# First and last attention turns, and the second layer's selection, restaged in a two-layer FP32R kernel on one core

**Trace summary.** How to read it: one execution, slowest core, us unless ns; L and a number is a source line. 1 busy time by engine, 2 the same in 40 slices (tenths; PEclk the granted TensorE clock), 3 DMA queues, 4 the chain that set the end, 5 groups by cost and what they waited for, 6 DMA issues and landing times.

```text
span 955.6 us, 13458 instructions
## 1 busy us (share of the span) xinstructions
PE 869.1 (91%) x5382; PEld 728.4 (76%) x5382; DVE 677.4 (71%) x814; ACT 357.9 (37%) x673; POOL 12.4 (1%) x15
## 2 busy tenths in 40 slices
PE   2979999997979999999979999999995799896997
PEld 2869989897867887888868888888784444685996
DVE  5788989989828997888876886444443574775764
ACT  5456676575443212122121212222221110674553
POOL 1100000000000000000000000000001000000000
PEclk9999999999979999999999999999997799897999
DMA  7002012020516001010010101006426504521000
GB/s 272 23 1 79 23 62 62 24 78 2 171 45 237 33 0 33 1 34 16 16 34 1 51 0 56 1 0 253 169 106 253 231 1 163 233 89 45 1 0 22
DMA packets 23760, 69.77 MB, mean 73 GB/s; under 512 B 2848, under 2 KB 11424, under 8 KB 21152
## 3 DMA queue, kind: packets, MB, share of 16 engines
q1 hardware_dynamic: 23232, 67.52, 19.3%
q0 software_dynamic: 480, 1.57, 0.4%
HBM read 55.98 MB, written 13.11 MB: 72 GB/s over the span
## 4 chain that ended last, share of the span: by engine, by line
PE 78%; DVE 12%; ACT 4%; issue 3%; DMA 3%; POOL 0%; SPq 0%; DVEq 0%; ACTq 0%
PE PS L730 24%; PE PS L748 11%; PE PS L858 6%; PE PS L582 6%; PE PS L943 5%; PE PS L611 4%; PE PS L796 4%; PE PS L668 3%; PE PS L955 2%; PE PS L906 2%; PE PS L634 2%; PE PS L625 2%; PE PS L651 1%; DMA h_dram<-h_tile 1%; DVE rowsum L1421 1%
## 5 line engine op out<-in xcount | busy, mean ns | idle before, releaser
L730 PE MATMUL PS<-ys,wtabA 128*128 (+1 forms) x576 | 136.9, 394 | 7.0 <-DVE wtabA L1361 5.1
L730 PEld LDWEIGHTS PS<-ys,wtabA 128*128 128x128 f32 x576 | 109.5, 191 | 30.9 <-issue 7.1
L582 PE MATMUL PS<-xs,w_sb 128*128 128x256 f32 x768 | 98.2, 291 | 24.2 <-DVE xs L1373 17.3
L582 PEld LDWEIGHTS PS<-xs,w_sb 128*128 128x128 f32 x768 | 96.7, 200 | 25.6 <-issue 25.6
L1107 ACT ACTIVATE sg<-PS 128x512 f32<-128x512 f32 x44 | 26.3, 599 | 213.4 <-PE PS L730 213.4
L730 PE MATMUL PS<-ys,wtabB 128*128 (+1 forms) x384 | 89.7, 389 | 0.0
L730 PEld LDWEIGHTS PS<-ys,wtabB 128*128 128x128 f32 x384 | 72.1, 188 | 15.0
L1486 DVE TENSOR_TENSOR hf<-sg,PS 128x512 f32<-128x512 f32 x44 | 30.2, 685 | 64.2 <-ACT sg L1107 36.1
L748 PE MATMUL PS<-hs,wtabA 128*128 128x512 f32 x288 | 69.2, 389 | 0.0
L748 PEld LDWEIGHTS PS<-hs,wtabA 128*128 128x128 f32 x288 | 54.1, 188 | 11.2
L1278 DVE TENSOR_SCALAR spare<-bit,lut_diff,lut_sb 128x1536 int32<-128x1536 int32 x55 | 58.4, 1081 | 0.0
(11 more groups left out here) (204 smaller groups left out, 1427.4 us busy)
## 6 DMA issues: line engine op xcount, KB each, us to landing
idx_raw<-in_idx SPq DMA_DIRECT2D x22, 384.0 KB, 3.2
w_raw<-in_w SPq DMA_DIRECT2D x5, 1024.0 KB, 7.1
xr<-in_xT SPq DMA_DIRECT2D x8, 512.0 KB, 4.0
y_dram<-yc SPq DMA_DIRECT2D x8, 512.0 KB, 3.6
y_raw<-y_dram SPq DMA_DIRECT2D x4, 1024.0 KB, 7.6
x<-in_xT SPq DMA_DIRECT2D x1, 4096.0 KB, 15.8
wq_sb<-in_wq SPq DMA_DIRECT2D x2, 2048.0 KB, 7.5
h_dram<-h_tile SPq DMA_DIRECT2D x16, 256.0 KB, 2.0
```

The source lines that it names most:

```text
L582: mm = nc.tensor.matmul(out, w_sb[w][a][:, k, e * P:(e + 1) * P], xs[b][:, k, :], start=(n == 0), stop=(n == 3 * KD - 1))
L730: mm = nc.tensor.matmul(PS[:, 4 + 2 * p + q, :], w[a][:, q * D + k * P:q * D + (k + 1) * P], ys[b][:, k, bass.ds(c * CF, CF)], start=(n == ...
```

**Timings so far.**

| | before |
|---|---|
| median of 3 runs | 955.1 us (951.97 to 955.92) |
| profiled execution, its own time | 957.43 us |
| its span | 955.6 us |
| TensorE busy | 869.1 us (91%) |
| VectorE busy | 677.4 us (71%) |
| ScalarE busy | 357.9 us (37%) |
| mean granted TensorE clock | 0.966 of full speed |
| 24 to 48 us: TensorE, VectorE busy | 22.21, 17.63 us of 24 |
| 72 to 240 us (turns): TensorE, VectorE, ScalarE busy | 159.08, 150.44, 109.00 us of 168 |
| 300 to 660 us (FFN, first linear tiles): TensorE, VectorE busy | 352.75, 271.76 us of 360 |
| a unit's largest operation on VectorE (128x1536) | 1.08 us |
| gate or up product, 24 of 128x512 in the chain | 5.76 us |
| one qkv tile in the chain | 3.44 us |
| key copy, one of 16 for each turn, on ScalarE | 0.36 us |

**Computes.**

```python
x = x + L0_ffn(L0_cond(x))                     # attention, then FFN with w = lut[idx], INTER = 1376
h = einsum('btd,od->bto', x, W) + delta        # delta: rank-16 adapter of the sequence
scores = einsum('btd,d->bt', h, w_router)
_, idx = top_k(scores, 8); idx = sort(idx)
sel = h[b, idx].reshape(256, 512)
q, k, v = rms_norm(sel) @ (wq, wk, wv) + bias  # 16 query heads, 8 key/value heads of 128
q, k = rope(q, idx), rope(k, idx)
x1 = sel + causal_attention(q, k, v) @ wo      # over all 256 picked tokens
processed = x1 + mlp(rms_norm(x1))
gate = sigmoid(scores[b, idx])
out = x + h.at[b, idx].set(gate * processed + (1 - gate) * sel)
```

**Modification.** Three places are restaged; what is computed stays. (1) The loads of the first attention: the key weights come in four slices and the first x in two, then the query and value weights in halves, the indices and the output weights last; each slice is split into high and low as it lands and multiplied as it is ready. VectorE copies half of turn 0's keys. Three table units, not ten, are done before the first turn, and the units in turns and steps are dealt out anew (70 units at the end of the turns, not 76; the last table ends one step earlier). (2) In the last turns one half of an output projection moves behind the transposes of turn 6, and the FFN products of steps 0, 1 and 2 stand between the last turn's transposes, attention and output projection; some tiles of these steps get buffers of their own. (3) The ranking, gather, transposes and norm of the second layer go in two halves of 16 sequences: the first half among linear tiles 8 to 15, the second among the qkv tiles of the first half; the second attention's first two score groups stand before the last v tiles. The diff is cut to its core.

```diff
+        PARTS = [(1, 0, 1), (1, 1, 2), (1, 2, 3), (1, 3, 4), (0, 0, 2), (0, 2, 4), (2, 0, 2), (2, 2, 4), (3, 0, 4)]
...
-        IN_TURNS = GROUPS[0][1] + 1
-        BLOCK_STEPS = 5
-        UNITS_FIRST = 10
-        UNITS_TURN = [9] + [8, 11] * (IN_TURNS - 1) + [0]
-        UNITS_STEP = [4, 4, 4, 4, 3] * (NBLK - IN_TURNS) + [0] * (NSTEP - BLOCK_STEPS * (NBLK - IN_TURNS))
+        UNITS_FIRST = 3
+        UNITS_TURN = [6, 10, 9, 10, 9, 10, 9, 4]
+        UNITS_BLOCK = [[3, 3], [5, 5, 5, 4], [4, 4, 4, 4, 3], [4, 4, 4, 4, 3], [5, 5, 5, 4], [5, 5, 5, 4],
+                       [4, 4, 4, 4, 3], [4, 4, 4, 4, 3]]
+        UNITS_STEP = sum(UNITS_BLOCK, [])
+        UNITS_STEP += [0] * (NSTEP - len(UNITS_STEP))
         turn_unit = [UNITS_FIRST + sum(UNITS_TURN[:i]) for i in range(NCA + 1)]
         step_unit = [turn_unit[NCA] + sum(UNITS_STEP[:s]) for s in range(NSTEP + 1)]
-        assert turn_unit[NCA] == TREE * IN_TURNS and step_unit[NSTEP] == TREE * NBLK
-        begun_in_turn = {2 * b - 1: b for b in range(1, IN_TURNS + 1)}
-        made_in_turn = {2 * b: b for b in range(IN_TURNS)}
-        begun_in_step = {BLOCK_STEPS * n: IN_TURNS + n for n in range(NBLK - IN_TURNS)}
-        made_in_step = {s + BLOCK_STEPS - 1: b for s, b in begun_in_step.items()}
+        assert step_unit[NSTEP] == TREE * NBLK
+        begun_in_turn = {2 * b: b for b in range(1, GROUPS[1][0] + 1)}
+        made_in_turn = {2 * b + 1: b for b in range(GROUPS[1][0])}
+        for i in range(NCA):
+            assert i not in begun_in_turn or turn_unit[i] == TREE * begun_in_turn[i]
+        block_end = [sum(len(u) for u in UNITS_BLOCK[:n + 1]) for n in range(len(UNITS_BLOCK))]
+        made_in_step = {e - 1: GROUPS[1][0] + n for n, e in enumerate(block_end)}
+        begun_in_step = {e: GROUPS[1][0] + 1 + n for n, e in enumerate(block_end[:-1])}
...
+            load_w(0)
+            load_first_x(0)
+            load_w(1)
+            load_first_x(1)
+            for m in range(2, NPARTS - 1):
+                load_w(m)
+            load_idx(0)
             sp.dma_start(lut_sb[:, :], lut).then_inc(lut_in, 16)
-            load_idx(0)
-            sp.dma_start(w_raw[1][:, :, :], w0[1]).then_inc(w_in[1], 16)
-            sp.dma_start(xr[:, :, :], xT[:, :, 0:CA]).then_inc(x_in, 16)
-            load_idx(1)
+            load_w(NPARTS - 1)
             sp.dma_start(beta[:, :], cond).then_inc(consts_in, 16)
             sp.dma_start(mask[:, :], causal).then_inc(consts_in, 16)
-            for n in (0, 2, 3):
-                sp.dma_start(w_raw[n][:, :, :], w0[n]).then_inc(w_in[n], 16)
+            load_idx(1)
             load_x(1)
+            load_x(2)
             load_idx(2)
...
-            sp.wait_ge(s_done, NCA)
+            sp.wait_ge(k_done, 2 * NCA)
+            sp.wait_ge(q_done, 2 * NCA)
             for c in range(NCF - 1):
                 load_y(c)
             store_y(NCA - 2)
             store_y(NCA - 1)
             load_y(NCF - 1)
-            sp.dma_start(x1[:, :, :], xT).then_inc(x1_in, 16)
-            for h in range(2 * IN_TURNS + 2, 2 * NBLK):
+            sp.dma_start(x1[:, :, 0:TOK // 2], xT[:, :, 0:TOK // 2]).then_inc(x1_in[0], 16)
+            load_idx(2 * GROUPS[1][0] + 3)
+            sp.wait_ge(d_done, 2)
+            sp.dma_start(x1[:, :, TOK // 2:TOK], xT[:, :, TOK // 2:TOK]).then_inc(x1_in[1], 16)
+            for h in range(2 * GROUPS[1][0] + 4, 2 * NBLK):
                 load_idx(h)
...
+            for sb in range(NSB):
+                pool.wait_ge(rows_ready, sb + 1)
+                for i in range(2):
+                    pool.wait_ge(h_stored[i], 16 * HPAIR // 2 * (sb + 1))
+                nc.gpsimd.indirect_dma_start(out=hsel[:, sb, :], out_offset=None, in_=h_dram[0:TOK // NSB * (sb + 1), :],
+                                             in_offset=bass.IndirectOffsetOnAxis(ap=rowidx[:, sb:sb + 1], axis=0)
+                                             ).then_inc(sel_in[sb], 16)
+                for i in range(2):
+                    pool.wait_ge(out_stored[i], 16 * HPAIR // 2 * (sb + 1))
+                nc.gpsimd.indirect_dma_start(out=outsel[:, sb, :], out_offset=None, in_=out[0:TOK // NSB * (sb + 1), :],
+                                             in_offset=bass.IndirectOffsetOnAxis(ap=rowidx[:, sb:sb + 1], axis=0)
+                                             ).then_inc(outsel_in[sb], 16)
...
+            def first_slice(w, k, bank0, done):
+
+                for e in range(KD):
+                    out = PS[:, bank0 + e // 2, (e % 2) * CA:(e % 2 + 1) * CA]
+                    for n, (a, b) in enumerate(PASSES):
+                        mm = nc.tensor.matmul(out, w_sb[w][a][:, k, e * P:(e + 1) * P], xs[b][:, k, :],
+                                              start=(k == 0 and n == 0 and e % 2 == 0), stop=(k == KD - 1 and n == 2),
+                                              skip_group_check=True)
+                    if k == KD - 1 and e % 2:
+                        mm.then_inc(done, 1)
+
+            def first_keys():
+
+                for k in range(KD):
+                    part_ready(k)
+                    if k % 2 == 0:
+                        pe.wait_ge(x_first_hi, k // 2 + 1)
+                        pe.wait_ge(x_first_lo, k // 2 + 1)
+                    first_slice(1, k, k_bank(0), k_done)
+
+            def first_queries():
+
+                for k in range(KD):
+                    if k % 2 == 0:
+                        part_ready(KD + k // 2)
+                    first_slice(0, k, q_bank(0), q_done)
...
-            for i in range(NCA - 2):
-                turn(i)
-            scores(NCA - 2)
-            keys(NCA - 1)
-            queries(NCA - 1)
-            prob_transposes(NCA - 2)
-            out_project(NCA - 3)
-            attend(NCA - 2)
-            scores(NCA - 1)
-            values(NCA - 1)
-            out_project(NCA - 2)
-            prob_transposes(NCA - 1)
-            attend(NCA - 1)
-            out_project(NCA - 1)
-
-
-            pe.wait_ge(y_copied, 2 * NCA)
...
+            def gate_or_up(g, f, c, q):
+                blk = GROUPS[g][0] + f
                 w = [wtab(blk, a) for a in range(2)]
-                for q in range(2):
-                    n = 0
-                    for k in range(KD):
-                        for a, b in PASSES:
-                            mm = nc.tensor.matmul(PS[:, 4 + 2 * p + q, :], w[a][:, q * D + k * P:q * D + (k + 1) * P],
-                                                  ys[b][:, k, bass.ds(c * CF, CF)],
-                                                  start=(n == 0), stop=(n == 3 * KD - 1))
-                            n += 1
-                mm.then_inc(gu_done, 1)
+                n = 0
+                for k in range(KD):
+                    for a, b in PASSES:
+                        mm = nc.tensor.matmul(PS[:, 4 + 2 * (f % 2) + q, :], w[a][:, q * D + k * P:q * D + (k + 1) * P],
+                                              ys[b][:, k, bass.ds(c * CF, CF)],
+                                              start=(n == 0), stop=(n == 3 * KD - 1))
+                        n += 1
+                return mm
+
+            def gate_up(g, f, c):
+                gate_up_inputs(g, f, c)
+                gate_or_up(g, f, c, 0)
+                gate_or_up(g, f, c, 1).then_inc(gu_done, 1)
+
+            first_keys()
+            first_queries()
+            values(0)
+            part_ready(NPARTS - 1)
+            pe.wait_ge(ident_made, 2)
+            for i in range(NCA - 2):
+                turn(i)
+            scores(NCA - 2)
+            keys(NCA - 1)
+            queries(NCA - 1)
+            out_inputs(NCA - 3)
+            out_project_half(NCA - 3, 0)
+            prob_transposes(NCA - 2)
+            out_project_half(NCA - 3, 1)
+            attend(NCA - 2)
+            scores(NCA - 1)
+            values(NCA - 1)
+            out_project(NCA - 2)
+            pe.wait_ge(v_copied, 2 * NCA)
+            gate_up(0, 0, 0)
+            prob_transposes(NCA - 1)
+            pe.wait_ge(y_copied, 2 * NCA - 2)
+            gate_up_inputs(0, 1, 0)
+            gate_or_up(0, 1, 0, 0)
+            attend(NCA - 1)
+            gate_or_up(0, 1, 0, 1).then_inc(gu_done, 1)
+            out_project(NCA - 1)
...
+            gate_up(0, 2, 0)
+            pe.wait_ge(y_copied, 2 * NCA)
+            down(0, 0, 0)
+            down(0, 1, 0)
...
+                    if m == 8:
+                        transpose_scores(0)
+                    elif m == 10:
+                        transpose_ranks(0)
+                    elif m == 11:
+                        pick_tables(0)
+                    elif m == 14:
+                        transpose_selected(0)
...
-            pe.wait_ge(out_added, NPAIR)
-            pe.wait_ge(sel_in, 16 * NSB)
-            rows_to_columns(hsel, 4)
-            pe.wait_ge(ht_copied, KD)
-            pe.wait_ge(qkv_in, 64)
-            tiles = [(w, n) for w, n in ((wq_sb, 4), (wk_sb, 2), (wv_sb, 2))]
...
```

(168 more changed lines are left out.)

439 lines of the change are left out of this document (247 added, 192 removed).

**After the run.** Change in run time: -3.1%.

The changed kernel takes 924.79 us, the median of four runs (923.77 to 927.96), against 953.77 us for the kernel before, timed with it. The ratio is 0.9694, with a 95% interval of 0.9666 to 0.9722: 29 us less. The profiled execution took 927.96 us itself, the longest of the four, and its span is 926.2 us, 3 to 4 us above the spans of the other three (922.0 to 923.2 us). The profile before is of a long execution too (957.43 us), so the difference of the two spans, 29.4 us, is close to that of the medians. TensorE is busy for 866.7 of the 926.2 us, so its idle time fell from 86.5 to 59.5 us.

The account below looks back on a forecast made before the run. TensorE was taken to bound the kernel, busy 869.1 of 955.6 us. Gains of 11 + 2 + 6 + 5 + 14 + 2 + 2 = 42 us, less 4 for new waits, gave 917 us, range 904 to 932.

Parts of the forecast that it names:

- 4 us taken off: Whole kernel: deducted from the 42 us of gains for new waits, as VectorE ranks and rotates in the same stretch.
- Start: First 24 us: 256 KB slices in order of use let TensorE begin near 6 us and stay fed, about 11 us gained.
- 2 in turn 0: Turn 0: half the first key copies moved to VectorE and an exponential moved forward give some 2 us more.
- The opposite way that was named: Turns and selection: probabilities 4 us late in eight turns, 10 us rank stalls, about 959 us; chance of slower 0.02.
- End of the attention: Last probabilities and probT copies: FFN products fill TensorE's waits, VectorE's chain grows; counted as 6 us gained.
- Tables one step earlier: FFN tables: finishing one step earlier should remove the 5.1 us wait for wtabA, counted as 5 us.
- Selection: Behind the last linear tile: halves hide under linear and qkv tiles, 14 us counted of 15.8 us of serial waits.
- 2 for the clock: Selection stretch, where the clock is 0.75: 2 us counted as gain for the clock.
- Second attention: Second attention: scores that start earlier give 2 us.

**Why the prediction was right in size, and where its steps missed.**

The forecast was 917 us, from 42 us of gains and 4 us taken off; 924.8 us were measured, 29 us less than before. The main cause of the gain is the one forecast: TensorE, which sets the pace of most stretches, waits less at the start and in the selection. With the old order of the loads alone put back the kernel took 932.6 us, and with the first half's selection alone put back behind the linear tiles 931.9 us, against 924.8: together 15 us by the medians and 18 by the ratios to the kernel before. Most of the rest is the turns' gain, which no run shows by itself. That the sum came so near is in part luck: turns 1 to 6 gave 14.9 us that no step had named, while the named steps together fell 27 us short, and only 4 us had been taken off for new waits. The misses lie at the seams, where another engine or the load queue was next in line.

- **Start: 11 us and 2 in turn 0 were forecast.** The 11 us are right: the first product came 11.1 us earlier and the first scores 12.1 us. The 2 us of turn 0 are not: from scores to scores it took 28.8 us for 26.7, since TensorE, now early, waits 3.5 us before the keys of turn 1 and runs them at a granted clock of 0.80 instead of 1.00 (14.3 us for 11.8). By the trace, though no run varied this, it waits there for the split of their x, which VectorE does behind the output weights and table units, and for the same reason VectorE takes up the scores of turn 0 only 3.5 us after they are ready, where it had been 0.8 us. The step that failed: the moved key copies and exponential were to bring the softmax forward, but VectorE began it late. Turn 1 gave 4.4 us instead, a wait of 3.7 us before the keys of turn 2 being gone. With the old order of the loads put back, the first product was 10.8 us later, 8.2 us of this lasted to the end of the turns, and the kernel's time rose by 8 to 9 us. So the turns give little of the start back: their length is TensorE's, which is busy for 163.69 of 168 us there, VectorE for 155.77. The opposite way that was named, probabilities late in every turn, did not come: TensorE waits 1.2 us for them in all.
- **A gain that was not forecast: turn 6.** The forecast read the longest wait for probabilities, 6.0 us, as that of the last turn. The timeline puts it in turn 6, the last but one; the last turn's was 1.28 us. The changed kernel has turn 6 in 23.7 us from scores to scores, where it had taken 32.0 us. The half projection moved into the wait gave 2.9 us of this: with it put back turn 6 took 26.6 us. Of the rest some 2.7 us are the low clock that had followed the long wait (transposes 3.67 us for 2.23, projection 7.15 us for 5.92 in the other turns). The rest goes with the fewer table units on VectorE in that turn, 9 for 11, which is read from the trace and was not varied by itself.
- **End of the attention: 6 us less were forecast.** Wrong sign: the stretch from the last scores to FFN step 12 grew from 132.2 to 137.1 us. The products did fill the waits for probabilities and probT. The step that failed is the one on VectorE: the forecast charged its longer chain (the y split and four units) with a little, but it was already 4.9 us behind when the last scores were done, and it decides when the FFN's first product can start. With the half projection of turn 6 put back TensorE came 2.6 us later to this place, and neither that product's start (239.5 against 239.7 us) nor the kernel's time (924.8 both) changed. Next comes the wait for x1, placed ahead of the hidden product of step 2: with the FFN begun earlier, the load, which must follow the attention's last store, had become late. TensorE stood 5.4 us for it; with the wait moved to where x1 is used the kernel took 920.7 us, 4.1 us less. Of the 4.9 us of growth, 2.7 are the low clock of the FFN's first product, which half of the profiles of kernels with the same wait do not show; without it the stretch would still be 2 us longer than before, not 6 shorter.
- **Tables one step earlier: 5 us.** The wait went as forecast, but the 5 us did not arrive. The 5.1 us wait is gone, and with the old pace of one block the kernel took 930.3 us, 5.5 us more by the medians and 3.1 by the ratios, with a wait of 5.6 us in that place. Yet from FFN step 12 to the last linear tile the kernels before and after both take 347 us (347.0 and 347.3). The step that failed is that earlier tables would be free: with five units a step on VectorE new waits for the hidden product came, 4.5 us between 380 and 480 us, and the low clock behind one of them (24 products took 7.33 us for 5.60). At the old pace of that block 3.1 us of these were gone.
- **Selection: 14 us and 2 for the clock.** The chain was hidden as forecast, and among the qkv tiles TensorE waited for no part of the second half. The step that failed is that no wait stood behind the chain: the first half of wq is issued behind the stores of the last linear tile, at 710.3 us, and lands 7.4 us later. Before, the gather covered this load, which was issued 17.4 us ahead of the first qkv product; now it is the stall of 10.1 us, and the clock falls as it did before. So the gap between the linear map and qkv went from 19.9 to 10.1 us, 9.8 us for the 16 forecast. With this load issued before the last four tiles' stores the kernel took 913.8 us, 11 us less, and the gap was gone. It is the largest miss that one edit removed.
- **Second attention: 2 us.** Nothing: from the first qkv product to the end 208.2 us before and 208.4 us after. The wait for its first probabilities fell only from 4.0 to 2.9 us, and the first qkv tile lost 3 us to the low clock, where the first three together had lost 1.8 us before.

In sum, 12.1 us at the first scores, 12.8 us in the turns, 4.9 us back at the end of the attention, 0.2 us back in the FFN and the linear map, 9.8 us in the selection and 0.1 us back behind it: 29.4 us between the two profiles.

**What to carry to other kernels.**

When a serial chain is to be hidden, list everything that was waiting behind its cover, loads in the queue and buffers that come free late above all, and ask of each when it would arrive with the chain gone: here a 2 MB load took 10 of 20 us. Filling a wait of the engine that sets the pace is worth something only if the engine it waits for next is not already late. Look at how long that engine leaves its input lying once it is ready (4.9 us here), for that lag eats what the filling gains. When work starts earlier, waits placed for convenience ahead of their use (x1) turn into stalls, so put each wait at the operation that needs it.

**What the runs showed of the hardware.**

A wait of TensorE cost more than its length when the clock fell behind it. After the 10.1 us stall the first qkv tile took 6.42 us at a granted clock of 0.57, and the next 3.44 us at 1.00; without the stall the first took 3.6 us. "TensorE: Matmul & The Clock Gate" of the Trainium skill, section "What's actually happening", has two levels, 1.2 GHz idle and 2.4 GHz busy. The trace agrees: a product of these tiles takes 592 ns in the median and up to 1191 ns in the tile behind the stall.

A shorter wait did not always do it. Ahead of the FFN's first product TensorE stood 2.9 to 3.0 us in the profiles of six kernels, and that product then took 8.52, 8.45 and 7.32 us in three of them and 5.71, 5.72 and 5.72 us in the others. The same stretch in the changed kernel, and in the one with only the wait for x1 moved (length, busy time of the engines with instructions, clock, DMA share, GB/s):

```profile
239.66:243.00 3.34, 3.34 (x8) 2.66 (x9) 3.34 (x6) 0.00 (x0) 0.00 (x0) 0.50 0.48 160
...
239.66:243.00 3.34, 3.34 (x15) 2.77 (x16) 3.34 (x6) 0.00 (x0) 0.00 (x0) 1.00 0.48 155
```

The first stands at the lower level, 0.50 or 1.2 GHz, with 8 products, the second at the upper, with 15. Waits of other lengths differ as well: behind one of 1.85 us in the changed kernel's FFN 24 products took 7.33 us, behind one of 1.56 us 5.73. So 2 to 3 us between two profiles can arise at a place that no edit touched, and a comparison of stages should look at the product's own time first.
